# Gate logits as extra columns of two projections, and tokens sorted in groups of 8 items instead of 4

## What was changed

The gate's product is taken out of the normalised tokens. The rows of the gate's weights, scaled by norm2_w, become four extra columns of w_dkv, and their product with Wo (made once) four extra columns of w_o. Wq and Wdkv are scaled by norm1_w once, on VectorE. So z_c and y1 are 132 wide, y1's last four columns are the logits up to the factor rrms, and steps xt and lg go. Steps z_c and xm move from VectorE to GpSimd, and y1 and p_mv have two buffers. GROUPS changes from sixteen groups of 4 to seven of 8 and two of 4: 155 tiles instead of 176. The sizes of the sorted regions (REGION, ROWS) and of the tile tables follow from GROUPS. The step lists are ordered anew.

```diff
-GROUPS = [4] * 16
+GROUPS = [8] * 7 + [4] * 2
...
 ORDER_B = {
-    "pe": "cq0 tt0 cq1 tu0 cq2 bs cpv1 zt tt1 cq3 lat cot1 bpt cq4 cq5 at lt q k mt tu1 y rank td0 tt2 ck0 cnt ck1 "
-          "td1 v xt ck2 tu2 bra ck3 ck4 lg cpv0 bzt td2 cot0 ck5 bt",
+    "pe": "cq0 cq1 cq2 bs tt0 cpv1 zt cq3 lat tu0 cot1 tt1 cq4 cq5 lt bpt at rank q mt k tu1 y td0 ck0 cnt ck1 td1 "
+          "ck2 tt2 bra bzt v tu2 cpv0 ck3 ck4 cot0 td2 bt ck5",
-    "sp": "gl xload park keep md qkr ts0 tl0 ts1 tl1 qkw ts2 tl2",
+    "sp": "gl park xload md qkr ts0 keep tl0 ts1 tl1 qkw ts2 tl2",
...
-        w_dkv = sb("w_dkv", [P, LAT])
+        w_dkv = sb("w_dkv", [P, LAT + E])
-        w_o = sb("w_o", [P, D])
+        w_o = sb("w_o", [P, D + E])
...
+                elif name == "z_c":
+                    pool.wait_ge(p_rstd_done, n + 1)
+                    if n >= 4:
+                        pool.wait_ge(y1_done, n - 3)
+                    for c in range(TC):
+                        last = nc.gpsimd.tensor_scalar(z_c[:, n % 4, c, 0:D], x_mid[:, n % 4, c, :], p_mv[:, n % 2, c, 0:1],
+                                                       p_rstd[:, 0, c:c + 1], ALU.subtract, ALU.mult)
+                    last.then_inc(z_done, 1)
...
+                elif name == "xm":
+                    pool.wait_ge(y_rrms, n + 1)
+                    if n >= 2:
+                        pool.wait_ge(scattered[n % 2], 32 * (n // 2))
+                    for c in range(TC):
+                        last = nc.gpsimd.tensor_scalar(xm[:, n % 2, c, :], y1[:, n % 2, c, 0:D], rrms[:, c:c + 1], None, ALU.mult)
+                    last.then_inc(xm_done, 1)
...
                 elif name == "scat":
                     g = GROUP_OF[n]
                     pool.wait_ge(placed, n + 1)
+                    pool.wait_ge(xm_done, n + 1)
...
-                    nc.scalar.activation(z_t[:], side(name, n)[:, 0:T], ACT.Copy, scale=col[:, 0:1]).then_inc(zt_sb, 1)
+                    nc.scalar.copy(z_t[:], side(name, n)[:, 0:T]).then_inc(zt_sb, 1)
...
-                elif name == "xt":
-                    act.wait_ge(xt_ps, n + 1)
-                    if n >= 2:
-
-                        act.wait_ge(lg_ps, n - 1)
-                    nc.scalar.activation(xm_t[:, n % 2, :], side(name, n)[:, 0:T], ACT.Copy, scale=col[:, 1:2]).then_inc(xt_sb, 1)
...
-                    shifted(z_c[:, n % 4, :, :], lambda c: x_mid[:, n % 4, c, :], p_mv, p_rstd[:, 0, :]).then_inc(z_done, 1)
...
                 elif name == "l_norm":
+                    for c in range(TC):
+                        nc.vector.tensor_scalar(z_c[:, n % 4, c, D:D + E], side("lat", n)[:, c * (LAT + E) + LAT:(c + 1) * (LAT + E)],
+                                                p_rstd[:, 0, c:c + 1], p_rstd[:, 2, c:c + 1], ALU.mult, ALU.mult)
...
-                elif name == "xm":
+                elif name == "route":
                     dve.wait_ge(y_rrms, n + 1)
-                    if n >= 2:
-                        dve.wait_ge(scattered[n % 2], 32 * (n // 2))
-                    for c in range(TC):
-                        last = nc.vector.tensor_scalar(xm[:, n % 2, c, :], y1[:, c, :], rrms[:, c:c + 1], None, ALU.mult)
-                    last.then_inc(xm_done, 1)
-                elif name == "route":
-                    dve.wait_ge(lg_ps, n + 1)
-                    nc.vector.tensor_tensor(logits[:], side("lg", n)[:, 0:TC * E].rearrange("p (c e) -> p c e", e=E),
-                                            b_gate[:].unsqueeze(1).to_broadcast([P, TC, E]), ALU.add).then_inc(lg_read, 1)
-                    dve.wait_ge(lg_read, n + 1)
+                    for c in range(TC):
+                        last = nc.vector.scalar_tensor_tensor(logits[:, c, :], y1[:, n % 2, c, D:D + E], rrms[:, c:c + 1], b_gate[:],
+                                                              ALU.mult, ALU.add)
+                    link(last)
...
-                        last = mm(ps[:, c * LAT:(c + 1) * LAT], z_t[:, c * P:(c + 1) * P], w_dkv[:])
+                        last = mm(ps[:, c * (LAT + E):(c + 1) * (LAT + E)], z_t[:, c * P:(c + 1) * P], w_dkv[:])
...
-                        last = mm(ps[:, c * D:(c + 1) * D], att_t[:, c * P:(c + 1) * P], w_o[:])
+                        last = mm(ps[:, c * (D + E):(c + 1) * (D + E)], att_t[:, c * P:(c + 1) * P], w_o[:])
...
-                elif name == "xt":
-                    pe.wait_ge(xm_done, n + 1)
-                    transpose2(take(name, n), lambda c: xm[:, n % 2, c, :], xt_ps)
-                elif name == "lg":
-                    pe.wait_ge(xt_sb, n + 1)
-                    ps = take(name, n)
-                    for c in range(TC):
-                        last = mm(ps[:, c * E:(c + 1) * E], xm_t[:, n % 2, c * P:(c + 1) * P], w_gate[:])
-                    last.then_inc(lg_ps, 1)
+                elif name == "wog":
+                    mm(take(name, n)[:, 0:E], w_ot, w_dkv[:, LAT:LAT + E]).then_inc(gated_ps, 1)
```

More of the change, by code:

```diff
@@ L77 @@
         ("first", "f0 f1 f2 f3 f4 f5 f6 f7 fpv0 fpv1 wtf0 wtf1 fot0 fot1 fdiv0 fdiv1 xmid bs bmax bexp bpt bra"),
-        ("pro", "p_mom p_rstd p_norm zt lat l_mom l_rstd l_norm q rq lt k rk v qk_s qk_h qk_r qk_m qk_l qkw"),
+        ("once", "wog wogc"),
+        ("pro", "p_mom p_rstd p_norm z_c zt lat l_mom l_rstd l_norm q rq lt k rk v qk_s qk_h qk_r qk_m qk_l qkw"),
         ("core", "cq0 cq1 cq2 cq3 cq4 cq5 mt mc md ck0 ck1 ck2 ck3 ck4 ck5 csel0 csel1 csel2 csel3 csel4 csel5 "
                  "cpv0 wtc0 cot0 cdiv0"),
-        ("post", "cpv1 wtc1 cot1 cdiv1 at y y1 acc y_rms xm xt lg route"),
+        ("post", "cpv1 wtc1 cot1 cdiv1 at y y1 acc y_rms xm route"),
         ("sort", "rank pos scat park"),
@@ L91 @@
 ORDER_START = {
[6 rows of a table removed]
-    "pool": "csel0 p_rstd f_rstd csel1 f_nat gy f_xz csel2 csel3 y_rms l_rstd acc csel4 scat qk_s csel5 f_val xmid",
[3 rows of a table added]
+    "pool": "csel0 p_rstd z_c f_rstd csel1 f_nat gy f_xz csel2 csel3 y_rms xm l_rstd acc csel4 scat qk_s csel5 f_val xmid",
     "sp": "xload ts0 gl tl0 keep ts1 tl1 ts2 fw tl2 md fr fs qkr park qkw",
@@ L101 @@
 ORDER_A = {
[6 rows of a table removed]
-    "pool": "p_rstd f_rstd l_rstd f_nat gy qk_s f_xz csel0 y_rms csel1 csel2 scat acc csel3 f_val xmid csel4 csel5",
-    "sp": "gl fw xload fr ts0 tl0 park md ts1 fs tl1 qkr ts2 keep tl2 qkw",
[6 rows of a table added]
+    "pool": "p_rstd f_rstd z_c l_rstd gy f_nat csel0 qk_s csel1 csel2 y_rms f_xz xm csel3 f_val acc csel4 xmid csel5 "
+          "scat",
+    "sp": "fw ts0 tl0 md xload gl fr fs qkr park ts1 keep tl1 ts2 tl2 qkw",
 }
 ORDER_B = {
[5 rows of a table removed]
-    "pool": "p_rstd gy l_rstd f_rstd qk_s f_xz y_rms csel0 acc csel1 csel2 xmid scat csel3 csel4 csel5",
-    "sp": "gl xload park keep md qkr ts0 tl0 ts1 tl1 qkw ts2 tl2",
[3 rows of a table added]
+          "qk_r bra route wtc0 qk_l cdiv0 ty2",
+    "act": "tx0 zt bexp tr0 tx1 lt at bpt mc tr1 qk_h ck0 ck1 ck2 tx2 qk_m v tr2 bzt ck3 ck4 ck5 bt",
+    "pool": "p_rstd gy f_rstd l_rstd z_c qk_s y_rms f_xz csel0 csel1 csel2 xm acc xmid csel3 scat csel4 csel5",
+    "sp": "gl park xload md qkr ts0 keep tl0 ts1 tl1 qkw ts2 tl2",
 }
 ORDER_END = {
[5 rows of a table removed]
-    "pool": "f_xz p_rstd l_rstd gy y_rms qk_s csel0 csel1 acc csel2 csel3 xmid scat csel4 csel5 f_rstd",
[3 rows of a table added]
+    "pool": "f_xz p_rstd z_c l_rstd gy y_rms xm qk_s csel0 csel1 acc csel2 csel3 xmid scat csel4 csel5 f_rstd",
     "sp": "md qkr ts0 xload tl0 ts1 tl1 ts2 gl tl2 park keep qkw",
@@ L168, in index @@
         return FETCH_AT.get(r + 1 if name == "gl" else r)
+    if stage == "once":
+        return 0 if r == LAG["pro"] + 1 else None
     if stage == "group":
@@ L185 @@
 PAIR_USERS = {f"f{u}" for u in range(8)} | {f"cq{u}" for u in range(6)} | {f"ck{u}" for u in range(6)} | {"bs"}
-SIDE_USERS = set("fpv0 fpv1 fot0 fot1 xc hs bzt bt bpt bra zt lat q lt k v mt cpv0 cpv1 cot0 cot1 at y xt lg rank cnt".split())
+SIDE_USERS = set("fpv0 fpv1 fot0 fot1 xc hs bzt bt bpt bra zt lat q lt k v mt cpv0 cpv1 cot0 cot1 at y rank cnt wog".split())
 SIDE_USERS |= {f"{x}{k}" for x in ("tt", "tu", "td") for k in range(SLOTS)}
@@ L215, in __call__, with build @@
         self.engine.wait_ge(self.sem, self.count)
-def build(nc, x, wb, wq, wqr, wdkv, wuk, wukr, wuv, wo, gate, experts, gate_b, cols, cst, out):
+def build(nc, x, wb, wq, wqr, wdkv, wuk, wukr, wuv, wo, wot, gate, experts, gate_b, cols, cst, out):
     with ExitStack() as ctx:
@@ L239, in build @@
         before_b, ones_b = sb("before_b", [P, P], BF16), sb("ones_b", [P, P], BF16)
-        minus_half = sb("minus_half", [P, 2 * TC])
+        halves = sb("exponents", [P, 3 * TC])
         rms_eps = sb("rms_eps", [P, TC])
@@ L270, in build @@
         x_mid = sb("x_mid", [P, 4, TC, D])
-        p_stats, p_mv = sb("p_stats", [P, TC, 6]), sb("p_mv", [P, TC, 2])
-        p_ve, p_rstd = sb("p_ve", [P, 2, TC]), sb("p_rstd", [P, 2, TC])
-        zr, z_c = sb("zr", [P, TC, D]), sb("z_c", [P, 4, TC, D])
```

(105 more changed lines are left out.)

## The computation

```python
x = L0_attn_a_x
x = x + attn_a(layernorm(x))     # 16 heads, softmax of centred correlations, 256 x 256
x = x + ffn(layernorm(x), ...)
x = x + attn_b(layernorm(x), W)  # banded attention, |i - j| <= 64
x = x + ffn(layernorm(x), ...)

def ffn(x):
    x = x + mla_attention(rmsnorm(x, norm1_w))  # q; latent = layernorm(x @ Wdkv.T); k, v; rope; causal; @ Wo.T
    return x + moe(rmsnorm(x, norm2_w))

def moe(x, gate_w, gate_b, W1, b1, W2, b2):
    logits = x @ gate_w.T + gate_b              # 4 experts
    onehot = one_hot(argmax(logits, axis=-1))
    h = relu(einsum('btd,ehd->bteh', x, W1) + b1)   # 512 wide
    y = einsum('bteh,edh->bted', h, W2) + b2
    return einsum('bted,bte->btd', y, onehot)
```

## The kernel as it stood

| what | value |
|---|---|
| median of three runs | 2185.02 us |
| profiled execution, its own time | 2193.65 us |
| its span in the trace | 2191.7 us |
| PE busy | 1867.1 us (85%) |
| DVE busy | 1581.5 us (72%) |
| ACT busy | 1204.1 us (55%) |
| POOL busy | 1140.0 us (52%) |
| mean granted TensorE clock | 0.934 |
| DMA | 339.00 MB, mean 155 GB/s |
| expert tiles | 176 |

### One profiled run, no edit

How to read it: one execution, slowest core, us unless ns; L and a number is a source line. 1 busy time by engine, 2 the same in 40 slices (tenths; PEclk the granted TensorE clock), 3 DMA queues, 4 the chain that set the end, 5 groups by cost and what they waited for, 6 DMA issues and landing times.

```text
span 2191.7 us, 55498 instructions
## 1 busy us (share of the span) xinstructions
PE 1867.1 (85%) x19328; PEld 1256.4 (57%) x19360; DVE 1581.5 (72%) x4837; ACT 1204.1 (55%) x2385; POOL 1140.0 (52%) x1296
## 2 busy tenths in 40 slices
PE   4787889898898898898989889898889898988773
PEld 1444446555555555565656666666666666666563
DVE  3575766777776767677788888888889888788500
ACT  3565556666656566656645555555555555555421
POOL 3244443445555555545456566666656666555523
PEclk9798889999999899999999999999999999999966
DMA  4344445656565555555445555555555555545564
GB/s 154 108 138 137 137 146 174 194 144 180 145 177 145 163 152 169 155 169 158 140 132 166 155 166 156 166 155 166 155 160 159 157 163 159 159 130 157 149 175 116
DMA packets 320019, 339.00 MB, mean 155 GB/s; under 512 B 29568, under 2 KB 269440, under 8 KB 319744
## 3 DMA queue, kind: packets, MB, share of 16 engines
q1 hardware_dynamic: 295536, 316.71, 48.2%
q0 software_dynamic: 22528, 16.79, 4.3%
q10 hardware_dynamic: 1680, 1.95, 0.3%
HBM read 218.65 MB, written 115.87 MB: 153 GB/s over the span
## 4 chain that ended last, share of the span: by engine, by line
PE 44%; DVE 22%; DMA 14%; SPq 10%; issue 6%; ACT 3%; POOL 2%; POOLq 0%; DVEq 0%; ACTq 0%
PE side L986 27%; PE pair L986 12%; DMA c_stack<-terms_c 7%; DVE maxima L881 7%; PE side L997 4%; SPq L428 3%; SPq L421 3%; DMA w_tile<-in_experts 3%; DMA c_stack<-max_t 2%; DVE xm L900 1%; DVE z_f L768 1%; ACT probs_f L645 1%; PE side L1184 1%; DVE y_sq L892 1%; SPq L479 1%
## 5 line engine op out<-in xcount | busy, mean ns | idle before, releaser
L881 DVE TENSOR_REDUCE maxima<-pair 128x4 f32<-128x1024 f32 (+1 forms) x384 | 459.0, 1218 | 76.3 <-PE pair L986 73.7
L720 ACT ACTIVATE probs_c<-pair 128x1024 f32<-128x1024 f32 x384 | 386.4, 1030 | 193.2 <-PE pair L986 192.8
L590 POOL TENSOR_SCALAR_AFFINE_SELECT probs_c<-probs_c 128x512 f32<-128x512 f32 (+1 forms) x384 | 310.8, 820 | 142.1 <-ACT probs_c L720 134.6
L986 PE MATMUL pair<-c_stack 48*128 48x256 bf16 (+3 forms) x4096 | 302.5, 248 | 48.1 <-DMA c_stack<-max_t 37.9
L645 ACT ACTIVATE probs_f<-pair 128x1024 f32<-128x1024 f32 x256 | 259.1, 1025 | 77.5 <-PE pair L986 76.9
L741 ACT ACTIVATE hidden<-side,w_tile 128x128 f32<-128x128 f32 x704 | 201.0, 371 | 157.0 <-PE side L986 156.3
L621 POOL DMA_INDIRECT whole<-y_by_expert,place x128 | 205.6, 1607 | 109.8 <-DMA whole<-acc_parked 71.3
L986 PEld LDWEIGHTS pair<-c_stack 48*128 48x128 bf16 (+1 forms) x4096 | 163.8, 95 | 149.4 <-DMA c_stack<-max_t 55.7
L986 PE MATMUL side<-x_tile_t,w_tile 128*128 128x128 f32 x1408 | 223.1, 307 | 14.2 <-ACT x_tile_t L735 9.2
L986 PE MATMUL pair<-qmask_b,halves_b 64*128 64x256 bf16 (+1 forms) x1536 | 180.7, 314 | 57.2 <-DMA c_stack<-terms_c 30.5
L584 POOL TENSOR_TENSOR qk<-rope_a,rope_b 128x512 f32<-128x512 f32 x64 | 81.4, 1272 | 283.5 <-issue 143.1
(11 more groups left out here) (162 smaller groups left out, 3431.7 us busy)
## 6 DMA issues: line engine op xcount, KB each, us to landing
w_tile<-in_experts SPq DMA_DIRECT2D x176, 578.0 KB
c_stack<-terms_c SPq DMA_DIRECT2D x256, 192.0 KB
f_stack<-terms_f SPq DMA_DIRECT2D x128, 192.0 KB
terms_c<-qk_part_h SPq DMA_DIRECT2D x128, 192.0 KB
terms_c<-qk_part_m SPq DMA_DIRECT2D x128, 128.0 KB
x_tile<-rows_by_expert SPq DMA_DIRECT2D x176, 64.0 KB
y_by_expert<-y_tile SPq DMA_DIRECT2D x176, 64.0 KB
terms_c<-qk_part_l SPq DMA_DIRECT2D x128, 64.0 KB
```

Source lines behind the costliest of these rows:

```text
L590: nc.gpsimd.affine_select(block_, block_, [[0, V if part < 2 else 2 * V], [1, P]], ALU.is_ge, zero, base=0, channel_multiplier=-1).then_in ...
L720: nc.scalar.activation(dst.rearrange("p (j i) q -> p i j q", i=2), pair(name, n)[:].rearrange("p i (j q) -> p i j q", q=w), ACT.Exp).then_ ...
L881: nc.vector.reduce_max(maxima[:, c, :].rearrange("p (i j) -> p i j", i=2)[:, :, j:j + nj], ps[:].rearrange("p i (j k) -> p i j k", j=nj), ...
L986: return nc.tensor.matmul(o, lhs_t, rhs, start=start, stop=stop, skip_group_check=over)
```

## A guess before measuring

TensorE and VectorE were taken to share the limit in the steady rounds. 149 us of TensorE work removed, counted at 70%, gave -105 us; the tail +65; net -40, so 2143 us, range 2090 to 2185.

## On the chip

Run time went up by 2.1%.

The changed kernel takes 2234.2 us (median of 4 runs, 2231.3 to 2242.96), the kernel before 2187.84 us beside it; the ratio is 1.021, 95% interval 1.018 to 1.024. It is slower by 2.1%; the forecast was 2143 us and faster. The profiled execution took 2242.96 us, its span is 2241.0 us, and the mean granted clock fell from 0.934 to 0.897.

What follows compares the result with a forecast made beforehand.

Steps and rivals of the forecast that it cites:

- the longer tail: After the last item: 7 more tiles at 5.5 us (38) and 6 more lone fetches at 4.5 us (27), +65 us.
- the gain in the steady rounds: While items flow: 71 + 78 = 149 us of TensorE work leave, counted at 70%, -105 us.
- the other side's case: VectorE and the c_stack round trip hold steady rounds: only -50 us there, tail +75, 2210 us; slower was given 0.09.
- has room at about 60%: GpSimd, about 60% busy, can take xm and z_c (67.7 and 38.5 us) from VectorE.
- 21 tiles at 2.8 us: Expert tiles fall from 176 to 155 with the new groups; each costs TensorE 2.8 us.
- the gate's 71 us: On TensorE, the products with w_gate (41.3 us) and the transposes of xm (29.8 us) go away.

## Review

### Why the prediction was wrong

**The main cause of the slowdown is the longer tail, and it was foreseen.** By the round tables, a group of 8 leaves 20 tiles and ten lone fetches behind the last item instead of 13 and four, with nothing to overlap. From the last item's p_rstd (GpSimd's first step in the feed-forward block) to the end the kernel took 250.5 us in place of 192.1. The prediction counted +65 us (38 for seven tiles at 5.5 us, 27 for six fetches at 4.5 us); the traces show +28.7 up to the last tile, 4.1 us a tile, and +29.9 for the fetches, 5.0 each, 58.6 in all. A run with the groups of 4 put back and the gate left as changed took 2181.4 us, 0.7% under the kernel before beside it; a run of the kernel before with the new groups alone took 2247.3 us, 2.3% over it. The two parts of the tail were not run apart; their sizes are read from the traces.

**The step that failed is the gain in the steady rounds.** The prediction took 149 us of TensorE work out of them, counted 70% as time, -105 us, and named TensorE and VectorE, busy 87 to 90% in the second layer, as the limit; the new step lists it counted at nothing. All up to the last item's p_rstd gave 9.2 us. The error is not in the counts: the tiles fell to 155, the gate's products and transposes went. It is in taking a busy share of about 89% for a limit, in both layers, though only the second was argued. In the kernel before with the groups of 8 alone, 28 fewer tiles took 6.7 us off the rounds behind the start instead of 78. With the changed gate, groups of 4 or of 8 gave the same rounds, 36.2 or 36.4 us in the first layer and 26.7 in the second. VectorE was not relieved in the second layer at all: it lost z_c and xm there, but got the logits and the gate's columns of z_c, and is busy 133 to 134 of 150 us in place of 130 to 132.

**What paces the first layer is a loop through SyncE.** Each round SyncE stands at the step that waits for the maxima's transpose on ScalarE (484.6 us of waits in the changed kernel, 321.0 before), then issues small rows and large loads in its order; they land behind each other; TensorE's first product of the next round waits for c_stack. Here is that loop in the chain of the changed kernel, in the first layer:

```profile
765.70 0.37 ACT max_t L724
766.08 0.75 SPq L427
...
774.11 0.73 SPq L420
...
775.66 0.69 SPq L420
...
776.39 9.52 DMA c_stack<-terms_c
785.91 0.05 issue
785.96 1.06 PE pair L1005 x8
```

From max_t to the product it is 20 us, of which neither TensorE nor VectorE determines any; the rest of the round, about 18 us, the chain spends mostly on TensorE's products. The kernel before showed the same landing in its chain, 7% of its span by the page; the prediction named it only as the other side's case.

Turning SyncE's list alone, with all engines' work left as it was, moved the first layer's median round from 36.4 us to 39.9 (c_stack ahead of f_stack's load and rows) and to 31.1 (f_stack's load early, small rows first); with c_stack ahead of max_t's rows, which then landed late, it stayed (36.1 by the median, and 794.8 us for items 9 to 31 in place of 788.0). The run with 31.1 us took 2176.7 us in all, 57 us less than the changed kernel.

The list that held the rounds came with the change. For the first layer the new step lists moved the load of f_stack (fr) from ahead of the maxima's rows (md) to behind them:

```diff
-    "sp": "gl fw xload fr ts0 tl0 park md ts1 fs tl1 qkr ts2 keep tl2 qkw",
+    "sp": "fw ts0 tl0 md xload gl fr fs qkr park ts1 keep tl1 ts2 tl2 qkw",
```

A round of the kernel before on SyncE, columns as above:

```profile
759.71 3.00 SPq L421 DMA_DIRECT2D f_stack<-terms_f  x4
...
771.18 2.00 SPq L428 DMA_DIRECT2D c_stack<-max_t  x2
...
773.76 1.33 SPq L428 DMA_DIRECT2D f_stack<-shift_f  x2
...
777.93 3.05 SPq L421 DMA_DIRECT2D c_stack<-terms_c  x4
```

From the maxima's rows to the first issue of c_stack it is 6.8 us here, 8.0 in the changed kernel and 3.0 in the run with f_stack's load early. That run reached the last item's p_rstd 84 us earlier than the kernel before, near the 105 forecast, though its traced execution was the fastest of ten, 9 us under their median. How much of it the removed TensorE work gave, and how much the order alone, is open: the kernel before was not run with that order.

**In the second layer the chain now runs through GpSimd, which cost little.** For most of a round it follows GpSimd's steps in their order:

```profile
1522.56 1.10 POOL rows_by_expert L628
...
1524.95 1.68 POOL probs_c L599 x2
1526.63 1.32 POOL p_rstd L536
...
1528.15 1.73 POOL whole L638
```

The forecast that GpSimd "has room at about 60%" looked at a busy share and not at steps that stand one behind the other in a loop. But the move did no harm: with z_c and xm back on VectorE the median round was 27.3 us in place of 26.7, and items 34 to 63 took 797.4 us in place of 793.9. That VectorE, busy 133 of 150 us, is the next limit right behind is likely and was not tested.

**TensorE's relief was partly taken back by dearer products.** Its busy time fell by 74 us (1867.1 to 1793.0), not by the 130 that 21 tiles at 2.8 us and the gate's 71 us come to. The products that read c_stack, qmask and f_stack got dearer, though they are as many as before: over all their shapes, by the page, those of c_stack went from 302.5 to 325.9 us, of qmask from 180.7 to 200.6, of f_stack from 106.9 to 116.7, 53 us together. The stretch of the changed kernel around the landing of c_stack at 776.39 us in the chain of its first layer, above; columns, behind the window and its length: busy us (instructions) of PE, PEld, DVE, ACT, POOL, then granted clock, DMA share, GB/s:

```profile
776.00:781.00 5.00, 4.35 (x74) 2.54 (x66) 3.23 (x13) 2.03 (x4) 2.25 (x3) 1.00 0.52 182
781.00:786.00 5.00, 0.82 (x13) 0.47 (x14) 1.28 (x7) 2.37 (x4) 4.43 (x7) 0.67 0.99 260
786.00:790.00 4.00, 3.50 (x26) 1.85 (x27) 2.28 (x8) 2.31 (x3) 2.36 (x3) 0.50 0.86 258
790.00:793.00 3.00, 3.00 (x17) 2.11 (x16) 2.57 (x9) 1.14 (x4) 1.65 (x3) 0.51 0.16 45
793.00:796.00 3.00, 3.00 (x48) 2.21 (x48) 2.01 (x4) 1.09 (x3) 1.31 (x2) 1.00 0.02 5
```

TensorE does 0.82 us of work in the five before 786 us, the granted clock goes to 0.50, its lower level of 1.2 GHz, and the 6.5 us of matmuls behind run at it. The page "TensorE: Matmul & The Clock Gate" of the Trainium skill, section "What's actually happening", says that the idle state is the throttled one and that activity releases it; this trace agrees. In the run with f_stack's load early, where the waits for c_stack fell from 95.5 to 40.1 us, the mean granted clock was 0.922 in place of 0.897, the three groups took 305.1, 182.3 and 105.3 us, and TensorE was busy 1748.4 us with the same work. So the dearer products come and go with that wait; that the clock accounts for all of it is argued, since no run held the clock alone fixed.

### What to carry to other kernels

Before work removed from a busy engine is counted as time, follow the chain over two whole rounds and see whether it stays on that engine: at a busy share of 89% this one kept 9 of 105 us forecast, and in the first layer the rounds closed through SyncE's order of issues, which the change itself had altered. A larger group of pipelined work is paid where the pipeline ends: count what is left when the last item is through, tiles and one-a-round fetches, and price it without overlap. In a list of transfer issues, try putting a load out as soon as its source is written, and letting the small rows that somebody waits for go ahead of the large loads: here that took a round from 36.4 to 31.1 us.

### What had not been expected of the hardware

Rows of 4 KB landed 6.4 us after their issue when a large load had been issued just before them, and 9.2 to 9.9 us behind two loads; in a round of the kernel before, with no such load just ahead, they landed in 1.79 us (737.95 us in its chain). The place in SyncE's list, not the size, set their time. On GpSimd f_rstd, two elements a partition, took 1005 ns on average in the changed kernel and 690 before, and VectorE's qk_rest, untouched by the change, 904 ns and 693; the median f_rstd took 727 ns, 687 before, so that single long ones (up to 1367) raise the mean. GpSimd's busy time had risen from 1140.0 to 1340.8 us beside it, but the two moved steps are not the cause: with z_c and xm back on VectorE it was 1170.2 us, and f_rstd and qk_rest still took 997 and 897 ns on average. The cause is open.
